# Two transformer blocks on eight cores: loads on one queue, epsilon on VectorE, an unsplit last MLP group, and new orders for every engine

## The chip, the cores and the metric

The kernel runs on all 8 cores of one Trainium2 chip. Its time is the device time of the slowest core in microseconds (us), and a figure for a kernel is the median of its runs. The profile and the trace are those of one execution, taken on its slowest core. In the profile PE is TensorE, PEld TensorE's weight load, DVE is VectorE, ACT is ScalarE, POOL is GpSimd and SP is SyncE, which here only issues DMAs.

## The reference, cut to what matters

`x` is (4, 512, 256) and the context (4, 64, 192). Each batch goes through two blocks; both have 16 heads of 16.

```python
def L0(x, y):                                   # block 0
    q, (k, v) = ln(x) @ Wq, ln(y) @ Wkv          # cross-attention to the context
    x = x + softmax_attention(q, k, v) @ Wproj + bproj
    return x + gelu(ln(x) @ W1 + b1) @ W2 + b2   # 256 -> 1024 -> 256, exact gelu

def L1(x, ctx):                                 # block 1: every weight is fake-quantized
    fq = lambda w: (clip(round(w / delta) + zp, 0, 255) - zp) * delta   # delta, zp from min and max of w
    x = x + self_attention(ln(x))                # q1, k1, v1, o1
    x = x + cross_attention(ln(x), ctx)          # q2, k2, v2, o2
    hidden, gate = split(ln(x) @ fq(ff1_w).T + ff1_b)
    return x + (hidden * gelu_tanh(gate)) @ fq(ff2_w).T + ff2_b

# ln: (x - mean) / sqrt(var + 1e-5), then a gain and a bias
```

## The kernel before

Two cores share a batch, and each delivers 256 of its 512 rows. Self-attention in block 1 needs the keys of all 512, so a core computes block 0 for both halves; the second half's steps carry a prime in the orders below (`q:xa:0'`). Rows lie on the 128 partitions, two tiles to a half. All weights and activations stay in SBUF, and the results of TensorE go through eight PSUM banks.

**Steps and their names.** `xa` is the cross-attention of block 0, `sa` the self-attention, `xb` the cross-attention of block 1. `ctx` transposes the context, `ck` and `cv` make its keys and values, `q` the queries. `max` computes scores for the row maxima alone, VectorE reduces them, `neg` brings their negative into the form in which it can be added by a matmul; `kq` and `exp` then make the shifted scores, ScalarE the exponentials, `val` the products with the values, `out1` and `out2` transposes of the result and `out3` the output projection. `a1`, `a3`, `b1`, `b2` and `b3` are the layer norms: statistics on VectorE (`ln`, lines 1584 and 1586), epsilon and the power -1/2 on GpSimd (lines 952 and 955, both in `power`), the normalization on VectorE (`lz`, line 1591), the transposes on TensorE (`lt`, line 1119), and gain and bias on ScalarE and VectorE. `lb` on GpSimd (line 983) adds the bias of the following step to the rows, after `lz`, and for `b1` to `b3` after the split into high and low halves too.

Products that need more precision than the fast fp32r matmul gives are made from such halves: ScalarE rounds to fp32r (`hhi`, `hid`), VectorE or GpSimd subtract to get the rest (`hlo`, line 997, in the first MLP on GpSimd). The first MLP is `mlp0:m`, the gelu on ScalarE, and `down0:m`, in eight groups m of 128 hidden columns; the second is `mlp1:m`, gelu of the gate on ScalarE (line 1504), the multiply on VectorE (line 1721), `hid:m` on ScalarE (line 1509) and on VectorE (line 1726), `down1:m` on TensorE (line 1334), and `acc1` on VectorE (line 1715).

**Quantization.** The weights of block 1 come as they are. VectorE scans them for their extremes in 20 pieces (`stats`, lines 1739 and 1741), GpSimd computes scales from these (`scal`), ScalarE makes levels (`level`, line 1453) and GpSimd rounds them to integers (`int:0` to `int:19`, line 1004). The matmuls use the integers. The tile in which the second MLP's hidden values are kept lies over that of earlier levels, so that ScalarE's first gelu of it waits until the last integer is made.

**What sets the order.** Each engine runs its steps in the order of a table of names, `SEQUENCE`, one entry for each engine, and waits on semaphores in between. The tables were made ahead of time by a search over a model of the kernel, with tables of durations, delays and arrival times. Where in that model TensorE would stand idle, the kernel puts filler: `warm:n`, n fp32 matmuls of the 128x128 identity into a free bank (line 1070; each shows as two records in the trace). The start is filled with 23.

**Loads.** Loads go out in the order of `FIRST`: SP issues all but three, which `BY_ACT_QUEUE` gives to ScalarE's queue: the context, which is loaded twice, onto partitions 0 to 63 and 64 to 127, and the keys' and values' weights of `xa`, `k0` and `v0`.

## Time and profile before

| what | before |
|---|---|
| time, three runs | 156.91, 156.23, 155.89 us; median 156.23 |
| the profiled execution | 155.57 us, span on its slowest core 153.8 us |
| spans of the eight cores | 152.6 to 153.8 us |
| busy: PE, DVE, ACT, POOL | 95%, 75%, 64%, 45% of the span |
| DMA | 10.05 MB, most of it before 37 us |
| filler on PE | 174 records, 27.5 us |

"Busy" of PE includes the filler, which is why the table has it apart. 1.8 us of the profiled execution lie outside its span.

### The profile page before, as it was taken

Reading aid. Unit: us, or ns where it says so; the run is one execution under the profiler, and the core shown is the slowest. Engines: PE = TensorE matmul, PEld = TensorE weight load, DVE = VectorE, ACT = ScalarE, POOL = GpSimd, SP = SyncE. Lnnn points to the kernel's source line nnn. Section 1 sums busy time; section 2 is a strip of 40 time slices with the busy share of each in tenths; the row PEclk is TensorE's granted clock in tenths of the full one; section 3 lists DMA queues with packets and bytes.
Section 4 is the critical chain, followed back from the end, with each engine's and each line's share of the span. In section 5 each row is a group of like instructions: output and inputs, shape, how many; then the busy total and the mean of one; then the engine's idle time right before and its main releaser. Section 6 shows DMA issues by size and latency. Waiting matters only on the chain.

```text
span 153.8 us, 3589 instructions; the slowest of 8 cores (152.6 to 153.8 us)
## 1 busy us (share of the span) xinstructions
PE 146.1 (95%) x1300; PEld 123.1 (80%) x1300; DVE 115.2 (75%) x259; ACT 97.7 (64%) x185; POOL 69.7 (45%) x132
## 2 busy tenths in 40 slices
PE   5989999999999999999999989999999999999990
PEld 5978576877899998899888876565688878889990
DVE  5658979999999998969999998971056752772772
ACT  2131159981786859999998999999811266434840
POOL 7302425495498989966777800000003960127000
PEclk9999999999999999999999999999999999999999
DMA  4899999971000000000000000000000000000002
GB/s 129 134 281 311 322 316 321 335 292 60 4 2 0 0 0 4 0 0 4 0 2 0 4 0 0 2 4 0 4 0 0 0 4 0 4 0 0 0 4 70
DMA packets 3105, 10.05 MB, mean 65 GB/s; under 512 B 464, under 2 KB 1360, under 8 KB 2448
## 3 DMA queue, kind: packets, MB, share of 16 engines
q1 hardware_dynamic: 2704, 9.33, 18.8%
q10 hardware_dynamic: 384, 0.49, 2.1%
q8 instruction: 11, 0.18, 0.5%
q14 instruction: 6, 0.05, 0.1%
HBM read 9.56 MB, written 0.26 MB: 64 GB/s over the span
## 4 chain that ended last, share of the span: by engine, by line
PE 69%; POOL 11%; DVE 8%; DMA 6%; issue 2%; ACTq 1%; ACT 1%; DVEq 0%; POOLq 0%
PE banks L1060 22%; PE banks L1070 7%; DMA w<-in_w_dram 6%; PE banks L1244 5%; POOL hid_lo L997 5%; PE banks L1231 5%; PE banks L1165 4%; PE banks L1206 4%; PE banks L1178 4%; PE banks L1310 3%; PE banks L1334 3%; PE banks L1119 3%; PE banks L1259 2%; PE banks L1269 2%; PE banks L1278 2%
## 5 line engine op out<-in xcount | busy, mean ns | idle before, releaser
L1070 PE MATMUL banks<-ident 128*128 128x128 f32 x174 | 27.5, 302 | 1.6 <-POOL ident L941 1.6
L1070 PEld LDWEIGHTS banks<-ident 128*128 128x128 f32 x174 | 24.3, 211 | 3.6 <-POOL ident L941 1.6
L952 POOL TENSOR_SCALAR vareps<-meanvar 128x2 f32<-128x2 f32 (+1 forms) x10 | 2.0, 197 | 43.9 <-DVE meanvar L1586 43.6
L1630 DVE TENSOR_REDUCE negmax_of<-banks 128x4 f32<-128x1024 f32 x16 | 19.2, 1221 | 0.5 <-PE banks L1165 0.2
L983 POOL TENSOR_TENSOR xs<-xs,rows 128x256 f32<-128x256 f32 x16 | 11.6, 741 | 11.7 <-DVE lo_b L1604 4.6
L1476 ACT ACTIVATE probs<-banks 128x1024 f32<-128x1024 f32 x16 | 15.6, 1026 | 0.4 <-PE banks L1206 0.2
L1741 DVE TENSOR_REDUCE ext<-raw 128x1 f32<-128x512 f32 (+1 forms) x20 | 13.2, 671 | 0.9 <-DMA raw<-in_w_dram 0.9
L991 POOL TENSOR_TENSOR w_lo<-w,w_hi 128x512 fp32r<-128x512 f32 x8 | 10.1, 1281 | 6.8 <-ACT w_hi L1363 6.8
L1739 DVE TENSOR_REDUCE ext<-raw 128x1 f32<-128x512 f32 (+1 forms) x20 | 12.9, 670 | 0.0
L997 POOL TENSOR_TENSOR hid_lo<-hid,hid_hi 128x256 fp32r<-128x256 f32 x16 | 11.5, 750 | 0.0
L1453 ACT ACTIVATE lev_kv<-raw,qs 128x512 int16<-128x512 f32 x12 | 8.4, 717 | 2.1 <-POOL qs L1053 2.0
L1004 POOL TENSOR_SCALAR ints<-lev_kv,qs 128x512 fp32r<-128x512 int16 x12 | 9.2, 771 | 0.8 <-ACT lev_kv L1453 0.8
L1310 PE MATMUL banks<-w_hi,hid_hi 128*128 128x256 f32 x32 | 9.5, 295 | 0.0
L1060 PE MATMUL banks<-hi_a,w_hi 128*128 128x256 f32 x32 | 9.2, 286 | 0.0
L1060 PE MATMUL banks<-lo_a,w_hi 128*128 128x256 f32 x32 | 9.1, 283 | 0.0
L1060 PE MATMUL banks<-hi_a,w_lo 128*128 128x256 f32 x32 | 9.1, 283 | 0.0
L1310 PE MATMUL banks<-w_lo,hid_hi 128*128 128x256 f32 x32 | 9.0, 283 | 0.0
L1310 PE MATMUL banks<-w_hi,hid_lo 128*128 128x256 f32 x32 | 9.0, 282 | 0.0
L1492 ACT ACTIVATE hid<-banks,vec 128x256 f32<-128x256 f32 x16 | 7.2, 472 | 2.8 <-PE banks L1060 2.8
L1244 PE MATMUL banks<-probs,vx 128*32 128x256 f32 x128 | 9.0, 387 | 0.0
L1389 ACT ACTIVATE full_b<-banks,vec 128x256 f32<-128x256 f32 (+1 forms) x8 | 3.9, 508 | 7.9 <-PE banks L1119 7.9
L1060 PE MATMUL banks<-hi_b,wide_k 128*128 128x256 f32 x32 | 8.1, 292 | 0.0
(222 smaller groups left out, 423.7 us busy)
## 6 DMA issues: line engine op xcount, KB each, us to landing
raw<-in_w_dram SPq DMA_DIRECT2D x3, 1024.0 KB, 24.3
raw<-in_w_dram SPq DMA_DIRECT2D x4, 512.0 KB, 15.6
w<-in_w_dram SPq DMA_DIRECT2D x2, 1024.0 KB, 16.7
rows<-in_rows_dram SPq DMA_DIRECT2D x1, 640.0 KB, 13.7
xs<-in_x_dram SPq DMA_DIRECT2D x2, 256.0 KB, 6.8
w<-in_w_dram SPq DMA_DIRECT2D x2, 256.0 KB, 6.8
w<-in_w_dram ACTq DMA_DIRECT2D x2, 192.0 KB, 9.0
out_dram<-xs SPq DMA_DIRECT2D x2, 128.0 KB, 2.2
```

The lines of the kernel that those rows point to most:

```text
L983: nc.gpsimd.tensor_tensor(xs[:, T * b + t, :], xs[:, T * b + t, :], rows[:, r, :], ALU.add).then_inc(S(f"biased{b}"), 1)
L991: nc.gpsimd.tensor_tensor(w_lo[:, o:o + ROUND], raw, w_hi[:, o:o + ROUND].bitcast(F32), ALU.subtract).then_inc(S("w_split"), 1)
L997: nc.gpsimd.tensor_tensor(hid0_lo[b][:, m, :], hid0[b][:, m, :], hid0_hi[b][:, m, :].bitcast(F32), ALU.subtract).then_inc(S("hid0_lo"), 1)
L1004: nc.gpsimd.tensor_scalar(ints1[:, o:o + ROUND], levels(int(rest[0])), qs[:, 4, i:i + 1], qs[:, 3, i:i + 1], ALU.min, ALU.max).then_inc(S( ...
L1060: last = nc.tensor.matmul(out_, lhs, rhs, start=(i == 0), stop=(i == len(pairs) - 1))
L1070: nc.tensor.matmul(o[:, 0:WARM_N], ident[:], ident[:, 0:WARM_N], start=True, stop=True)
L1244: mm = nc.tensor.matmul(bank(pv)[VW * j:VW * j + VW, 0:Q], vx[:, kt, h * VS:h * VS + VW], probs[:, (KT * qd + kt) % NP, j % 2 * 2 + j // 2 ...
L1310: mm = nc.tensor.matmul(o[:, t * D:t * D + D], lhs, rhs, start=(m == 0 and t == 0 and i == 0), stop=(m == M - 1 and i == 2), skip_group_ch ...
L1476: nc.scalar.activation(dst, o, ACT.Exp, scale=SCALE).then_inc(release(key), 1)
L1630: nc.vector.tensor_reduce(negmax_of[:, g, t, 4 * qd:4 * qd + 4].rearrange("p (h par) -> p par h", par=2), o.rearrange("p par (h k) -> p pa ...
L1739: nc.vector.tensor_reduce(ext[0:p_, c_max:c_max + 1], raw, AX.X, ALU.max).then_inc(S(which), 1)
L1741: nc.vector.tensor_reduce(ext[0:p_, c_min:c_min + 1], raw, AX.X, ALU.min, negate=True).then_inc(S(which), 1)
```

## The change

Six things change together. (1) `k0` and `v0` go to SP's queue, in a new order; the context is loaded once, onto 64 partitions, and doubled when ScalarE copies it out of PSUM; `x` is loaded with two neighbouring rows to a partition, 2 KB in one piece, and the output is stored to match. (2) Epsilon is added by VectorE, tile by tile, behind the statistics; GpSimd only takes the power. (3) The normalization `lz` of `a1` is done by ScalarE, with a shift that VectorE computes from the mean (`lm`). (4) The last group of the second MLP, m = 7, isn't split into halves: its `hid:7` on ScalarE and on VectorE go, and `down1:7`, four fp32r matmuls, becomes `last1:0` and `last1:1`, one fp32 matmul each. (5) The sum of the second MLP takes two banks, one for each tile, so that `acc1` and the store of tile 0 can start when `last1:0` is done. (6) The model's numbers for GpSimd, VectorE and the arrival of loads are others, the share and the least length of filler too, and all the orders have been searched again; the sizes of the fillers come out of that.

```diff
-FIRST = ("x0", "ctx", "vec", "k0", "q", "v0", "x1", "proj", "w1_2", "rows", "w1_0", "w2", "w1_3", "w1", "w1_1",
+FIRST = ("x0", "vec", "ctx", "q", "k0", "v0", "x1", "proj", "w1_2", "rows", "w1_0", "w2", "w1_3", "w1", "w1_1",
-BY_ACT_QUEUE = ("ctx", "k0", "v0")
+BY_ACT_QUEUE = ("ctx",)
+LZ_BY_ACT = ['a1']
-WARM_SHARE = 0.85
-WARM_LEAST = 0.45
+WARM_SHARE = 0.95
+WARM_LEAST = 0.5
...
-                            "(t p) d -> p t d", p=128)).then_inc(S(f"{what}_loaded"), 16)
+                            "(p t) d -> p t d", t=T)).then_inc(S(f"{what}_loaded"), 16)
...
-                pool.wait_ge(ready, n)
-                nc.gpsimd.tensor_scalar(eps, var, EPS, 1.0, ALU.add, ALU.mult).then_inc(S("vareps"), 1)
-                return nc.gpsimd.tensor_tensor(out_, eps, half[:, 0:eps.shape[1]], ALU.pow)
+                return nc.gpsimd.tensor_tensor(out_, var, half[0:var.shape[0], 0:var.shape[1]], ALU.pow)
...
+                    dve.wait_ge(S(f"mean{b}"), T * k + t + 1)
+                    nc.vector.tensor_scalar(vareps[b][:, t:t + 1], meanvar[b][:, t, 1:2], EPS, None, ALU.add).then_inc(
+                        S(f"vareps{b}"), 1)
+                elif name == "lm":
+                    nc.vector.scalar_tensor_tensor(out=shift[b][:, at_], in0=meanvar[b][:, at_, 0], scalar=-1.0,
+                                                   in1=rstd[b][:, at_], op0=ALU.mult, op1=ALU.mult).then_inc(
...
+                elif name == "lz":
+                        nc.scalar.activation(rowz[n, b][:, t, :], xs[:, T * b + t, :], ACT.Identity, bias=shift[b][:, t:t + 1],
+                                             scale=rstd[b][:, t:t + 1]).then_inc(S(f"rowz{b}"), 1)
...
+                elif name == "last1":
+                    t, acc = int(rest[0]), ("acc1", 0)
+                    drained(pe, (f"mlp1:{M - 1}", 0))
+                    nc.tensor.matmul(bank(acc)[:, t, 0:D], hid1[:, M - 1, t * 128:t * 128 + 128],
+                                     weight("ff2", M - 1, 0, D), start=False, stop=True,
+                                     skip_group_check=True).then_inc(done(acc) if t else S("acc1_first"), 1)
```

One line of the tables, GpSimd's last, shows how they differ:

```diff
-        lb:b2:1 int:17 ln:b3:0 ln:b3:1 lb:b3:0 int:18 int:19 lb:b3:1
+        ln:b3:0 int:16 ln:b3:1 lb:b3:0 int:17 int:18 int:19 lb:b3:1
```

TensorE at the start of the program, before: filler, both contexts' transposes, `lt:a1:0`, `ck:xa`, `q:xa:0`, filler, four `max`, `lt:a1:0'`.

```order
L1070 MATMUL banks<-ident 128x128 x23
L1080 MATMUL banks<-ident,ctx_z 96x128 x2
L1080 MATMUL banks<-ident,ctx_rows 96x128 x2
L1119 MATMUL banks<-ident,rowz_a_134 128x128 x4
L1060 MATMUL banks<-ctx_t_xa,w_50 128x64 x4
L1060 MATMUL banks<-full_a_135,w_50 128x256 x4
L1070 MATMUL banks<-ident 128x128 x3
L1178 MATMUL banks<-kcb_xa,qx_xa_140 128x256 x8
L1119 MATMUL banks<-ident,rowz_a_148 128x128 x4
```

The same place after; lines are ten further on (1080 is the filler, 1090 the context, 1129 the transposes, 1070 the products, 1188 the maxima).

```order
L1080 MATMUL banks<-ident 128x128 x24
L1090 MATMUL banks<-ident,ctx_z 96x64 x2
L1129 MATMUL banks<-ident,rowz_a_136 128x128 x4
L1080 MATMUL banks<-ident 128x128 x2
L1070 MATMUL banks<-ctx_t_xa,w_50 128x64 x4
L1070 MATMUL banks<-full_a_137,w_50 128x256 x4
L1070 MATMUL banks<-w_50,ctx_t_xa 128x256 x2
L1188 MATMUL banks<-kcb_xa,qx_xa_142 128x256 x8
L1090 MATMUL banks<-ident,ctx_rows 96x64 x2
L1129 MATMUL banks<-ident,rowz_a_150 128x128 x4
```

The product `cv` (`w` and `ctx_t_xa`) moved to where the three fillers were, the second context's transposes moved behind the maxima, and two fillers stand ahead of `ck`.

GpSimd at the end of the program, before: the last norm's additions and powers, the bias additions `lb:b3` (line 983) and the last integers (line 1004).

```order
L1004 TENSOR_SCALAR ints_59<-lev_kv,qs 128x512
L952 TENSOR_SCALAR vareps_114<-meanvar_112 128x1
L955 TENSOR_TENSOR rstd_116<-vareps_114,half 128x1
...
L983 TENSOR_TENSOR xs<-xs,rows 128x256
L1004 TENSOR_SCALAR ints_59<-lev_kv,qs 128x512 x2
```

And after, from the last power but one on (964 is the power, 993 the bias addition, 1014 the integers).

```order
L964 TENSOR_TENSOR rstd_116<-vareps_114,half 128x1
L1014 TENSOR_SCALAR ints_59<-lev_kv,qs 128x512
...
L993 TENSOR_TENSOR xs<-xs,rows 128x256
L1014 TENSOR_SCALAR ints_59<-lev_kv,qs 128x512 x3
```

One integer stands between the powers, and three instead of two behind the first bias addition.

ScalarE in the second MLP, before: the gelus (line 1504) and the high halves `hid` (line 1509).

```order
L1504 ACTIVATE hid_55<-banks,vec,qs 128x256 x3
L1509 CAST hid_hi<-hid_55 128x256
L1504 ACTIVATE hid_55<-banks,vec,qs 128x256
L1509 CAST hid_hi<-hid_55 128x256 x2
L1504 ACTIVATE hid_55<-banks,vec,qs 128x256 x3
...
L1509 CAST hid_hi<-hid_55 128x256 x4
```

And after (1525 the gelus, 1530 the high halves).

```order
L1525 ACTIVATE hid_55<-banks,vec,qs 128x256
L1530 CAST hid_hi<-hid_55 128x256
L1525 ACTIVATE hid_55<-banks,vec,qs 128x256 x3
L1530 CAST hid_hi<-hid_55 128x256 x3
...
```

The first high half moved ahead of the second gelu; of the eight gelus the last now ends the row, with nothing behind it. On TensorE the last order is `down1:0` to `down1:6`, `last1:0`, `last1:1`, as the groups are numbered; VectorE's is `mlp1:0 mlp1:2 mlp1:1 mlp1:3 hid:0 hid:2 mlp1:6 hid:1 hid:3 mlp1:5 mlp1:4 hid:5 hid:4 mlp1:7 hid:6 acc1:0 acc1:1`. In the first MLP the last `down0` group of the first half, `down0:7`, stood behind 18 of TensorE's 32 groups of `mlp0` and `down0` and now stands behind 22; between it and `lt:b1:0` stood seven groups and now stand five, behind that six and now four.

## Rows read from the trace of the kernel before

**Rows 1.** The profile's page: header, the chain's shares by engine, the filler's group.

```profile
span 153.8 us, 3589 instructions; the slowest of 8 cores (152.6 to 153.8 us)
...
PE 69%; POOL 11%; DVE 8%; DMA 6%; issue 2%; ACTq 1%; ACT 1%; DVEq 0%; POOLq 0%
...
L1070 PE MATMUL banks<-ident 128*128 128x128 f32 x174 | 27.5, 302 | 1.6 <-POOL ident L941 1.6
```

**Rows 2.** The timeline of the start: start, length, engine, line, operation, count, [idle before].

```profile
1.55 7.84 PE L1070 MATMUL banks<-ident 128*128 128x128 f32 x46 [1.55 <-POOL ident L941]
...
9.72 0.80 ACT L1369 ACTIVATE ctx_t_xa<-banks,vec 96x128 f32<-96x128 f32 x2 [5.20 <-PE banks L1080]
...
10.92 1.08 PE L1060 MATMUL banks<-ctx_t_xa,w 96*128 96x64 f32 x8 [0.65 <-DMA w<-in_w_dram]
...
19.49 1.89 PE L1060 MATMUL banks<-full_a,w 128*128 128x256 f32 x8
```

**Rows 3.** The chain of work that ended last, at the start: start, length, what.

```profile
1.94 8.85 DMA w<-in_w_dram
...
13.78 0.67 PE banks L1070 x6
```

**Rows 4.** Busy time in three stretches (PE, PEld, DVE, ACT, POOL, clock, DMA, GB/s).

```profile
0.00:9.20 9.20, 7.65 (x46) 7.65 (x47) 5.93 (x22) 1.49 (x2) 4.68 (x17) 1.00 0.71 144
...
19.50:31.20 11.70, 11.68 (x114) 8.44 (x112) 10.21 (x21) 9.62 (x20) 4.95 (x6) 1.00 0.98 324
...
40.50:66.30 25.80, 25.42 (x205) 24.56 (x206) 24.18 (x51) 20.43 (x47) 23.32 (x48) 1.00 0.01 2
```

**Rows 5.** The timeline of VectorE in the cross-attention of block 0, two scans.

```profile
20.28 0.69 DVE L1741 TENSOR_REDUCE ext<-raw 128x1 f32<-128x512 f32 x1 [0.91 <-DMA raw<-in_w_dram]
...
30.23 1.27 DVE L1739 TENSOR_REDUCE ext<-raw 128x1 f32<-128x512 f32 x2
```

**Rows 6.** The timeline of VectorE and GpSimd around norm `b1` in the first MLP.

```profile
55.24 0.76 DVE L1710 TENSOR_TENSOR xs<-banks,xs 128x256 f32<-128x256 f32 x2
...
56.90 0.18 DVE L1586 BATCH_NORM_AGGREGATE meanvar<-six 128x2 f32<-128x6 f32 x1
...
58.75 1.62 DVE L1591 TENSOR_SCALAR rowz_b<-xs,meanvar,rstd 128x256 f32<-128x256 f32 x2 [0.51 <-POOL rstd L955]
...
57.66 0.19 POOL L952 TENSOR_SCALAR vareps<-meanvar 128x2 f32<-128x2 f32 x1
57.99 0.72 POOL L955 TENSOR_TENSOR rstd<-vareps,half 128x2 f32<-128x2 f32 x1
58.71 0.77 POOL L1004 TENSOR_SCALAR ints<-lev_kv,qs 128x512 fp32r<-128x512 int16 x1
```

**Rows 7.** The timeline of VectorE while GpSimd is idle: a small operation, a normalization.

```profile
2.02 0.15 DVE L1533 TENSOR_SCALAR lower<-lower 128x1 f32<-128x1 f32 x1
...
14.33 0.73 DVE L1591 TENSOR_SCALAR rowz_a<-xs,meanvar,rstd 128x256 f32<-128x256 f32 x2
```

**Rows 8.** The chain: one group of the first MLP, the second context's keys, the end.

```profile
61.08 0.71 PE banks L1310 x6
...
89.53 0.41 DVE kcb_xb L1568
...
146.19 3.94 PE banks L1334 x32
```

**Rows 9.** The timeline of GpSimd, ScalarE and VectorE in the second MLP.

```profile
139.07 1.52 POOL L1004 TENSOR_SCALAR ints<-lev_kv,qs 128x512 fp32r<-128x512 int16 x2
...
140.69 1.48 ACT L1504 ACTIVATE hid<-banks,vec,qs 128x256 f32<-128x256 f32 x3 [3.05 <-POOL ints L1004]
...
141.35 1.40 DVE L1721 SCALAR_TENSOR_TENSOR hid<-banks,ffb,hid 128x256 f32<-128x256 f32 x3 [3.18 <-ACT hid L1504]
...
146.69 1.54 ACT L1509 CAST hid_hi<-hid 128x256 fp32r<-128x256 f32 x4
...
147.40 1.42 DVE L1726 TENSOR_TENSOR hid_lo<-hid,hid_hi 128x256 fp32r<-128x256 f32 x4
...
150.22 0.88 DVE L1715 SCALAR_TENSOR_TENSOR xs<-banks,prods,xs 128x256 f32<-128x256 f32 x2 [1.40 <-PE banks L1334]
```

More of the change, by code:

```diff
@@ L423, in mlp1 @@
             add(DVE_, st, 0, dve_us(Q), [(ACT_, st, 0)], free=[(st, 0)])
+            if m == M - 1:
+                for t in range(T):
+                    add(PE, f"last1:{t}", 0, F4, [(DVE_, st, 0), (PE, f"down1:{m - 1}", 0)] + ([(PE, "last1:0", 0)] if t else []))
+                break
             add(ACT_, f"hid:{m}", 0, act_us(Q) + 0.045, [(DVE_, st, 0)])
@@ L426, in mlp1 @@
             add(PE, f"down1:{m}", 0, 2 * F2, [(DVE_, f"hid:{m}", 0), weights("ff2")] +
-                ([(PE, f"down1:{m - 1}", 0)] if m else []), claim=[] if m else [("acc1", 0)])
-        add(DVE_, "acc1", 0, 2 * dve_us(D), [(PE, f"down1:{M - 1}", 0)] +
-            [(POOL_, f"lb:b3:{c}", 0) for c in range(len(sets("b3")))], free=[("acc1", 0)])
-        add(SP_, "store", 0, 0.1, [(DVE_, "acc1", 0)])
+                ([(PE, f"down1:{m - 1}", 0)] if m else []), claim=[] if m else pair("acc1", 0))
+        for t in range(T):
+            add(DVE_, f"acc1:{t}", 0, dve_us(D), [(PE, f"last1:{t}", 0), (POOL_, f"lb:b3:{set_of('b3', t)}", 0)],
+                free=pair("acc1", 0), behind=[(DVE_, "acc1:0", 0)] if t else [])
+        add(SP_, "store", 0, 0.1, [(DVE_, f"acc1:{T - 1}", 0)])
     add(ACT_, "table:start", 0, 2.4)
@@ L754, in program @@
     rstd = [new(f"rstd{b}", [128, T]) for b in range(G)]
+    shift = [new(f"shift{b}", [128, T]) for b in range(G)]
     half = new("half", [128, T])
@@ L1711, in _ @@
                 elif name == "acc1":
-                    dve.wait_ge(S("biased0"), T * (NORMS["b3"] + 1))
-                    o = filled(dve, key)
-                    for t in range(T):
-                        nc.vector.scalar_tensor_tensor(out=xs[:, t, :], in0=o[:, t * D:t * D + D], scalar=prods[:, 2:3],
-                                                       in1=xs[:, t, :], op0=ALU.mult, op1=ALU.add).then_inc(S("x_out"), 1)
+                    t, acc = int(rest[0]), ("acc1", 0)
+                    dve.wait_ge(S("biased0"), T * NORMS["b3"] + t + 1)
+                    if t:
+                        o = filled(dve, acc)
+                    else:
+                        dve.wait_ge(S("acc1_first"), 1)
+                        o = bank(acc)
+                    nc.vector.scalar_tensor_tensor(out=xs[:, t, :], in0=o[:, t, 0:D], scalar=prods[:, 2:3],
+                                                   in1=xs[:, t, :], op0=ALU.mult, op1=ALU.add).then_inc(S("x_out"), 1)
                 elif name == "mlp1":
```

191 lines of the change are left out of this document (101 added, 90 removed).

## Prediction

> **What bounds the kernel now.** I read the page first. The span is 153.8 us on core 5, the slowest of eight (152.6 to 153.8); the profiled run took 155.57 us, so 1.8 us lie around the span, and this run is 0.66 us under the median of the three shown, 156.23. TensorE holds 69% of the chain that ended last, GpSimd 11%, VectorE 8%, and 27.5 us of TensorE's busy time are filler, matmuls of the identity at line 1070 that make nothing [rows 1]. So "TensorE is 95% busy" does not mean that TensorE is the bound everywhere: filler stands just where TensorE waits for somebody. Next I read the start in the timeline. 46 filler records run from 1.55 to 9.39 us, the key product of the first cross-attention starts at 10.92, the query product of the second 256 rows at 19.49 [rows 2]. The chain lays the start to the load of `k0`, which lands at 10.79 on this core [rows 3]; but `ctx_t`, the product's other input, begins at 9.72 behind the filler and ends at 10.52 [rows 2], so the load is late by only some 0.3 us, and the filler comes next. From there I took the kernel in stages: the cross-attention bound by VectorE, the first MLP by TensorE, GpSimd and VectorE together, the self-attention by TensorE and ScalarE, and a tail that TensorE bounds. The start of core 5 passes to its end nearly unchanged, since each later stage waits for the one before.
>
> **Start and loads.** `k0` and `v0` go to SP's queue and come behind `x0`, the vectors and `q` there; `ctx` comes once instead of twice. There `k0` stands fourth; on the other queue it was asked for at 1.94 and landed at 10.79 [rows 3]. No row shows what it takes behind `q`; its 192 KB are asked for at about the same time as before, so 10.79 is the upper bound, and I estimate 8 to 9, ahead of `ctx_t`. Then the filler sets the start. It grows by one matmul (two records): at full clock six records take 0.67 us [rows 3], so +0.22. The transposes of the second context leave this place (two of four). Against the 0.3 us of the late `k0` I take +0.1 in all; the bounds are -0.5 (the load's whole lateness on the cores where it is worst) and +0.3. The DMA engines are the same sixteen whoever asks them: in the first 9.2 us they were busy for 71% of the time on average [rows 4], so one line instead of two cannot bring all of the loads forward.
> The Trainium skill says so too ("DMA: Bandwidth & Descriptors", Issuing engines are not separate DMA queues): DMAs issued by several engines end on the same 16 engines, and more issuers only save issuing time; by it the move gives no bandwidth and the gain in this step is nought.
> Behind the first query product the value product `cv` (four records of the query product's form, which takes 1.89 us for eight [rows 2], so 0.95) takes the place of six filler records (0.67 us [rows 3]), and no longer stands between the two query products: **-0.5** up to the second query product, -1.0 where `x1` had been late, 0 if the maxima on VectorE set the pace.
>
> **Cross-attention.** Between the sums for the first maxima and the last output of the first half, VectorE does thirteen scans of the quantized weights' extremes instead of twelve; two take 1.27 us, and VectorE is busy 10.21 of the 11.7 us from 19.5 on [rows 4, 5]: **+0.6**. The two first scans are now of `w1_0`, eleventh in the line of loads, where they were of the ninth: a scan already waited 0.91 us for its load at 20.28 [rows 5]. With the order changed such a wait can vanish or come ahead of the maxima: 0 to +1.5.
>
> **Epsilon.** GpSimd's addition takes 0.19 us, and the power starts 0.33 us after it (57.66 and 57.99 [rows 6]); this goes off GpSimd at every norm. VectorE gets a small operation per tile; its nearest row, a 128x1 TENSOR_SCALAR, shows 0.15 us [rows 7]. A norm over two tiles with one power so trades 0.33 for 0.3, and the addition of the first tile lies before the second tile's statistics. For norm a3, on the path, I take +0.2; for b2 and b3, which take their power per tile, -0.1 each. The first norm a1 moves to ScalarE, which is idle before the context: nought, within 0.3 either way, as the filler covers it.
> Here a row speaks against the change. The same normalization, two 128x256 operations, takes 0.73 us with GpSimd idle [rows 7] and 1.62 us while GpSimd works on an integer rounding of 0.77 us [rows 6]. VectorE's small additions for a3 and b1 now run while GpSimd is at such work, so each could take up to 0.77 us; four of them give at most +3.
> The Trainium skill states the reason ("SBUF — State Buffer", Who interferes with whom): some VectorE forms, among them tensor_scalar, can take a port pair shared with GpSimd, and who starts first holds it for the whole instruction. By it the addition waits for the running GpSimd operation; the rows above agree for the normalization, and none shows the small form beside GpSimd.
>
> **First MLP.** TensorE is busy 25.42 of 25.8 us [rows 4]. Its work stays the same; what counts is where it stands idle. The last down group of the first half now comes later, and five groups of 0.71 us [rows 8], 3.6 us, stand between it and the transposes of b1. The chain that must fit under them is: sum, statistics and mean, 1.84 in all (55.24 to 57.08), power (0.72), normalization (1.62 beside GpSimd) [rows 6]: 1.84 + 0.72 + 1.62 = 4.2, and up to 5.1 with GpSimd's running operation ahead of the power. So 0.6 to 1.5 us stand open. GpSimd gives back 0.33 us per norm; but only four groups instead of six stand behind b1's transposes, to cover their eviction and split ahead of self-attention's keys. I take **+0.6**, bounds -0.3 (the additions gone and nothing late) and +1.1.
>
> **Self-attention and second cross-attention.** `ck:xb` goes behind two evictions of keys that self-attention waits for; its piece of 0.41 us was in the chain [rows 8]; a level operation leaves ScalarE's run of exponentials. Filler grows here by some two matmuls, 0.22 us each [rows 3]. Sum **-0.3** (-0.7 to +0.3). Around the outputs, b2 and b3 three more filler matmuls are in the order; what they cost is their 0.22 us less what TensorE would have waited: **+0.3** (-0.2 to +0.6), with the epsilon's two times -0.1 in it.
>
> **Tail.** ScalarE's first gelu of the second MLP waits for all integers of GpSimd: it starts at 140.69, 0.1 us after the last of them [rows 9]. Before, two roundings (1.52 us from 139.07 [rows 9]) stood behind the bias addition; now three do. The bias addition waits for the split of the normalized rows, so the third cannot go ahead of it: +0.76, and the gelus start at 141.45. What follows, by the new order: gelu 0.49 each, multiply on VectorE 0.47 (starting 0.66 after the gelu), rounding to the high half on ScalarE 0.385, low half on VectorE 0.355 [rows 9]. `hid:0` on ScalarE now stands right behind the first gelu and waits for its multiply, until 142.6; gelus 2, 1, 3 to 144.5; three high halves to 145.65; gelus 6, 4, 5 to 147.1; `hid:6`, 5, 4 to 148.95, each behind its multiply; gelu 7 to 149.5; multiply 7 to 150.1, `hid:6`'s low half to 150.45. TensorE, until now never short of work from 146.19 (3.94 us for eight groups [rows 8]), waits for the last low half; then one group 0.49, and two fp32 matmuls of 256 columns, each two records of 0.236 (1.89 for eight at 19.49 [rows 2]), 0.94 instead of 0.49: to 151.9. The second `acc1`, of the form of the multiply, ends at 152.4. Before, the last one ended at 150.22 + 0.88 = 151.1 [rows 9], when both still came after all matmuls; so the first is hidden now, which is in the number. That is +1.3 with every wait as reckoned, +0.5 if the rounding found room ahead of the bias addition, +0.1 if the group left unsplit frees ScalarE and VectorE in time. I take **+1.1**.
>
> **Sum.** 0.1 - 0.5 + 0.6 + 0.2 + 0.6 - 0.3 + 0.3 + 1.1 = +2.1. On the profiled run, 157.7; on the median, 158.3; I say 158.0. The largest terms are those with a rival sign: start, first MLP and tail.
>
> **Rivals.** *The start pays and the tail absorbs* (faster): the start gives -0.3, `cv` -1.0 as `x1` is early on every core, VectorE's extra scan hides in the wait for TensorE, b1's chain fits (-0.3), self-attention -0.5, tail +0.1. Sum -2.0, 154.3. For it: filler can be replaced without loss wherever it stands, and 27.5 us of it are there; the unsplit group takes a rounding and a subtraction off two busy engines. Against it: VectorE without gaps in the cross-attention. It decides if `cv`'s new place brings the second query product to under 18.7 us. *All cancels*: as forecast, but the tail +0.5 and b1's chain under cover: +0.3 to +0.9, 156.7. *GpSimd holds VectorE* (slower, by the rule on ports): four additions at 0.4 on average beside GpSimd, +1.6 on the sum, 159.7. *The loads do nothing*: the filler sets the start, so nothing shows of the first line of the change; that is already in the forecast (+0.1 there).
>
> **How the numbers follow.** About 1% (1.6 us) is what a measurement of this kernel can tell from no change, so the bounds are 154.7 and 157.8. Forecast 0.50 (own range 157.2 to 158.8; 0.35 of it beyond 157.8), all cancels 0.20, start pays 0.20 (0.18 under 154.7), GpSimd holds 0.10. Slower 0.35 + 0.10 = 0.45; faster 0.18; the same 0.37. The range for 8 in 10 goes from 154.8, which leaves out most of the start's rival, to 160.0, where the port's rival ends.
>
> **What would show it.** Start: key product at about 11.0 on most cores, not waiting for `k0`; second query product 0.4 to 0.5 earlier. Last output of the first half no earlier than before. Epsilon's additions on VectorE 0.15, or 0.4 and more beside GpSimd. A gap on TensorE of 0.6 or more ahead of b1's transposes. First gelu of the tail 3.1 us or more after the first second-MLP matmul (before 2.4), and gaps on TensorE among the down groups. The forecast is wrong if the tail shows no gap, or if VectorE comes to the last output of the first half half a microsecond early.

## The result: the changed kernel is slower

| | before | after |
|---|---|---|
| median of four runs | 156.06 us (155.82 to 156.91) | 158.49 us (157.17 to 159.04) |
| ratio | | 1.0139, 95% interval 1.0093 to 1.0184 |
| the profiled execution, its span | 155.57, 153.8 us | 158.88, 157.0 us |
| spans of the eight cores | 152.6 to 153.8 us | 154.5 to 157.0 us |

The forecast was 158.0, slower by more than 1%. First the header and the chain's shares of the changed kernel's page, to be read against [rows 1].

```profile
span 157.0 us, 3622 instructions; the slowest of 8 cores (154.5 to 157.0 us)
...
PE 52%; POOL 14%; DVE 12%; DMA 9%; issue 5%; ACT 3%; SPq 3%; POOLq 1%; DVEq 0%; ACTq 0%
```

TensorE lost a quarter of its share of the chain to GpSimd, VectorE and the loads: the end now hangs on waits that TensorE's work covered before. The cores also lie further apart, by 2.5 instead of 1.2 us.

To see where, I cut every core's timeline at the first TensorE instruction of a step, at the end of the last product of `sa` with the values, and at the end of the last `acc1`, and took the mean over the eight cores. The fourth column is the forecast's term; the last is a kernel of the experiments below (e2), the change's edits but for the normalization of `a1`, with the orders of before.

| from ... to, us | before | after | forecast of the difference | edits, old orders |
|---|---|---|---|---|
| start, key product of `xa` | 10.54 | 10.53 | +0.1 | 10.29 |
| second query product | 8.64 | 8.05 | -0.5 | 8.66 |
| first output product of `xa` | 12.41 | 14.01 | +0.6 | 12.71 |
| first product of the first MLP | 8.31 | 8.18 | +0.2 | 8.73 |
| first keys of `sa` | 25.56 | 26.38 | +0.6 | 24.89 |
| end of the last product of `sa` | 44.86 | 44.39 | -0.3 | 44.94 |
| end of the last `acc1` | 40.13 | 41.65 | +0.3 + 1.1 | 40.09 |
| end of the span | 2.62 | 2.22 | 0 | 2.30 |
| sum | 153.07 | 155.40 | +2.1 | 152.62 |

**Start.** The timeline of the slowest core, against [rows 2]:

```profile
1.55 8.37 PE L1080 MATMUL banks<-ident 128*128 128x128 f32 x48 [1.55 <-POOL ident L955]
9.85 0.31 PE L1090 MATMUL banks<-ident,ctx_z 64*96 64x64 f32 x2
...
11.12 1.10 PE L1070 MATMUL banks<-ctx_t_xa,w 96*128 96x64 f32 x8
```

The filler runs without a gap into the context's transposes, and the key product waits for no load any more. The second context and the late `k0` are gone from here, yet the mean start stands where it was.

**Cross-attention.** VectorE waits for the bytes of a scan, first on core 6 in the timeline, then the waits of VectorE on core 1 (who waited for whom: us in total, times, longest):

```profile
20.38 0.69 DVE L1776 TENSOR_REDUCE ext<-raw 128x1 f32<-128x512 f32 x1 [1.36 <-DMA raw<-in_w_dram]
```

```profile
DVE ext L1776 <- DMA raw<-in_w_dram: 1.9, 1, 1.9
```

[rows 5] had such a wait of 0.91 on core 5; three of eight cores waited then, 0.2 us in the mean of all. Now seven wait, 0.8 us in the mean. The load `w1_0`, for which these two wait, landed between 17.8 and 20.4 us on the eight cores of this one execution.

**First MLP.** VectorE, GpSimd and TensorE around norm `b1` on core 6, against [rows 6]:

```profile
61.13 0.15 DVE L1611 TENSOR_SCALAR vareps<-meanvar 128x1 f32<-128x1 f32 x1
...
63.27 1.54 DVE L1624 TENSOR_SCALAR rowz_b<-xs,meanvar,rstd 128x256 f32<-128x256 f32 x2 [0.65 <-POOL rstd L964]
...
61.12 1.43 POOL L1007 TENSOR_TENSOR hid_lo<-hid,hid_hi 128x256 fp32r<-128x256 f32 x2
62.50 0.73 POOL L964 TENSOR_TENSOR rstd<-vareps,half 128x2 f32<-128x2 f32 x1
...
64.86 0.66 PE L1129 MATMUL banks<-ident,rowz_b 128*128 128x128 f32 x4 [1.20 <-DVE rowz_b L1624]
```

The gap on TensorE ahead of `b1`'s transposes is 1.20 us; before it was 0.24, on core 5:

```profile
60.42 0.66 PE L1119 MATMUL banks<-ident,rowz_b 128*128 128x128 f32 x4 [0.24 <-DVE rowz_b L1591]
```

The addition of epsilon takes 0.15 us beside a GpSimd subtraction. The power waits for the second tile's addition, which ends at 62.02, and then 0.48 us more for GpSimd's subtractions.

**Tail.** GpSimd, ScalarE, VectorE, TensorE and SP in the second MLP on core 6, against [rows 9]:

```profile
141.03 0.73 POOL L993 TENSOR_TENSOR xs<-xs,rows 128x256 f32<-128x256 f32 x1 [2.50 <-DVE lo_b L1637]
141.75 2.27 POOL L1014 TENSOR_SCALAR ints<-lev_kv,qs 128x512 fp32r<-128x512 int16 x3
...
144.11 0.56 ACT L1525 ACTIVATE hid<-banks,vec,qs 128x256 f32<-128x256 f32 x1 [3.79 <-POOL ints L1014]
145.30 0.41 ACT L1530 CAST hid_hi<-hid 128x256 fp32r<-128x256 f32 x1 [0.62 <-DVE hid L1758]
...
144.78 0.48 DVE L1758 SCALAR_TENSOR_TENSOR hid<-banks,ffb,hid 128x256 f32<-128x256 f32 x1 [3.92 <-ACT hid L1525]
...
151.67 0.36 PE L1344 MATMUL banks<-ints,hid_hi 128*128 128x256 f32 x1 [0.36 <-DVE hid_lo L1763]
...
153.18 1.03 PE L1351 MATMUL banks<-ints,hid 128*128 128x256 f32 x4
...
153.88 0.92 DVE L1752 SCALAR_TENSOR_TENSOR xs<-banks,prods,xs 128x256 f32<-128x256 f32 x2 [1.43 <-PE banks L1351]
```

The first gelu waits for three integers and starts 3.08 us after the bias addition's start at 141.03, where it was 2.34 (140.69 in [rows 9], and 138.35 for the addition of before, in the fence below); the first high half waits 0.62 us for the multiply; TensorE waits 0.36 for a low half among the down groups.

```profile
138.35 0.74 POOL L983 TENSOR_TENSOR xs<-xs,rows 128x256 f32<-128x256 f32 x1 [2.50 <-DVE lo_b L1604]
```

### The profile page after: what moved, and what is told of

Its sections match the earlier page's. It is cut to its first block, busy times and chain, and to the rows that moved or that the text cites. A ratio compares the mean times of both kernels' runs of the same rounds, so it can differ in the third digit from the quotient of the medians.

```text
span 157.0 us, 3622 instructions; the slowest of 8 cores (154.5 to 157.0 us)
## 1 busy us (share of the span) xinstructions
PE 148.3 (94%) x1312; PEld 124.2 (79%) x1312; DVE 114.2 (73%) x273; ACT 100.6 (64%) x188; POOL 67.9 (43%) x121
## 4 chain that ended last, share of the span: by engine, by line
PE 52%; POOL 14%; DVE 12%; DMA 9%; issue 5%; ACT 3%; SPq 3%; POOLq 1%; DVEq 0%; ACTq 0%
PE banks L1070 12%; DMA raw<-in_w_dram 9%; PE banks L1080 7%; POOL hid_lo L1007 6%; PE banks L1254 5%; PE banks L1216 4%; PE banks L1241 4%; PE banks L1188 3%; PE banks L1175 3%; PE banks L1279 2%; PE banks L1269 2%; POOL ints L1014 2%; PE banks L1320 2%; DVE hid L1758 2%; DVE negmax_of L1663 2%
## 5 line engine op out<-in xcount | busy, mean ns | idle before, releaser
L1080 PE MATMUL banks<-ident 128*128 128x128 f32 x186 | 28.8, 302 | 1.6 <-POOL ident L955 1.6
L964 POOL TENSOR_TENSOR rstd<-vareps,half 128x2 f32<-128x2 f32 (+1 forms) x10 | 6.6, 659 | 52.5 <-DVE vareps L1611 52.4
L1080 PEld LDWEIGHTS banks<-ident 128*128 128x128 f32 x186 | 25.7, 212 | 3.7 <-POOL ident L955 1.6
```

What stands on the lines that cost most here:

```text
L1080: nc.tensor.matmul(o[:, 0:WARM_N], ident[:], ident[:, 0:WARM_N], start=True, stop=True)
```

## The experiments

Two theories stand against each other. **The orders**: the loss lies in the new orders, at three places, and the edits are free or better. **The edits**: epsilon on VectorE, the fp32 group or the loads cost, and the orders are neutral. e1 to e4 ran on one chip, e5 to e8 on a second and e9 to e12 on a third, each set beside runs of the kernel before on its chip (medians 156.81, 156.71 and 158.25 us), to which the ratios refer. Stage lengths are means over eight cores, as above.

**e1: the integers early.**

```diff
-        ln:b3:0 int:16 ln:b3:1 lb:b3:0 int:17 int:18 int:19 lb:b3:1
+        int:16 int:17 int:18 int:19 ln:b3:0 ln:b3:1 lb:b3:0 lb:b3:1
```

> The changed kernel, but GpSimd makes the last four integers right behind lb:b2:1, in its idle time before the norm b3; nothing else moves. If the wait for the third integer is what costs in the tail: the first gelu of the second MLP starts right behind its gate product, some 2.5 us earlier than now, TensorE has no gap between its groups from the first second-MLP product to the last one, and the last acc1 comes 0.8 to 0.9 us earlier after the end of self-attention; the time is 0.7 to 1.0 us under the changed kernel's, 157.6. Rival, that the new order of ScalarE and VectorE (a high half right behind the first gelu) or the fp32 matmuls of the unsplit group set the tail: the gelus start earlier, but the gaps on TensorE stay and the end moves by 0.2 us at most.

157.37 us, ratio 1.0057 (1.0014 to 1.0099). From the end of `sa`'s output to the last `acc1` 35.76 us; the changed kernel took 36.70, the one before 35.41. The first gelu on its slowest core, then the chain's end:

```profile
141.44 0.57 ACT L1527 ACTIVATE hid<-banks,vec,qs 128x256 f32<-128x256 f32 x1 [1.94 <-PE banks L1072]
```

```profile
140.45 7.68 PE banks L1072 x64
148.12 3.44 PE banks L1346 x28
151.56 0.45 PE banks L1353 x2
```

The gelu now waits for its product, and the chain is TensorE without a gap. The 0.94 us are the forecast's "room ahead of the bias addition", and the wait for the integers is shown to be their cause, as GpSimd's order is all that differs. From the first product of the second MLP to the last `acc1` it takes 12.81 us, as in the kernel before (13.76 in the changed one), so the new order of ScalarE and VectorE costs nothing there once they start in time. The 0.35 us that are left to the kernel before lie ahead of that product (22.94 against 22.60), where two more filler matmuls stand (68 records against 64).

**e2: the edits with the orders of before.** The four tables are the old ones, with the names that the edits need; the filler is given in numbers as it was, less four matmuls that found no free bank. The normalization of `a1` goes back to VectorE with its order. The first two lines of the diff are against the changed kernel, the last two against the tables of before.

```diff
-LZ_BY_ACT = ['a1']
+LZ_BY_ACT = []
...
-        mlp1:5 mlp1:6 down1:0 ... down1:6 down1:7
+        mlp1:5 mlp1:6 down1:0 ... down1:6 last1:0 last1:1
```

> The changed kernel with all its edits (loads in one line, epsilon on VectorE, unsplit last group, two banks of the last sum) but one, a1's normalization, which is on VectorE again, and with the orders and the filler of the kernel before. If the loss is in the new orders: from the first MLP's first product to the first keys of self-attention 25.5 us (now 26.2 to 26.5), from the second query product to the first MLP 20.5 (now 21.5 to 22), tail without gaps, with the fp32 group +0.45, the first acc1 hidden -0.4 and the earlier store -0.5; time 155.2 to 156.2, no slower than the kernel before. Rival, that the edits themselves cost, epsilon on VectorE above all: the stages keep the lengths that they have now, and the time stays over 157.3.

155.16 us, ratio 0.9895 (0.9824 to 0.9965): faster than before, so the theory of the edits falls and that of the orders stands. Its stages are in the table above. The orders, with the filler and the one edit that went back with them, make the difference of 2.8 us in the mean span (155.40 less 152.62): the way to the first output product 1.3, the first MLP 1.5, the way from the end of `sa` to the last `acc1` 1.6, and the start 0.2, against 0.6 won ahead of the second query product, 0.6 ahead of the first MLP, 0.6 in `sa` and 0.1 at the end. (The 0.2 at the start is about one filler matmul, 24 there instead of 23, but executions scatter as much: e1, e3, e5, e9 and e10, with the new start, have 10.4 to 10.8, and e6, e7 and e8, with the old one, 10.0 to 10.4.) The expected gain came in part: the first MLP did better than expected (24.89), the tail did not gain 0.4 (40.09 against 40.13), the last stage 0.3 (2.30 against 2.62). In the tail the two edits cancel: from the first product of the second MLP TensorE's last matmul ends after 12.22 us instead of 11.83, with the unsplit group, and the last `acc1` after 12.81 in both kernels, since the first one no longer comes after all matmuls. On its slowest core VectorE waited for the load of `w1_0`, and TensorE barely for `b1`; VectorE's waits, then TensorE's timeline:

```profile
DVE ext L1788 <- DMA raw<-in_w_dram: 2.8, 1, 2.8
```

```profile
61.20 0.66 PE L1139 MATMUL banks<-ident,rowz_b 128*128 128x128 f32 x4 [0.24 <-DVE rowz_b L1634]
```

**e3: the scans of `w1_0` later.**

```diff
-        stats:0:0 stats:0:1 nlow:xa:0 stats:4:0 q:xa:0' stats:4:1 stats:5:1
+        stats:4:0 stats:4:1 nlow:xa:0 stats:5:1 q:xa:0' stats:0:0 stats:0:1
```

> The changed kernel, but VectorE scans the two pieces of k2 and of v2 that landed earlier ahead of the second step of neg, and the two pieces of w1_0 only behind the second half's query copy. If w1_0's late landing holds VectorE: on the cores where the shifted scores of the first cross-attention now start 11 to 11.5 us after the key product, they start 9.9 after it as on the others, the cores differ by under 1.6 us at the end instead of 2.5, and the time is 0.5 to 1.1 us under the changed kernel's. Rival, that the wait only moves to the next place where those pieces are scanned: the shifted scores start earlier, but the first MLP's first product does not, and the time stays within 0.3 us.

158.27 us, ratio 1.0097 (1.0048 to 1.0146). All cores have their shifted scores 1.85 us after the query product, but the way to the first output product is 14.05 us, as long as in the changed kernel (14.01): the wait moved to the next scan whose bytes were late. The rival was right. VectorE's waits on core 7:

```profile
DVE ext L1780 <- DMA raw<-in_w_dram: 2.5, 1, 2.5
```

**e4: five fillers fewer at the start.**

```diff
+            if not busy:
+                n -= 5
```

> The changed kernel with five filler matmuls fewer at the start (19 instead of 24), and one more ahead of the first key product. If the filler sets the start and VectorE's scans of w1_0 the rest: the key product starts 0.9 to 1.1 us earlier, on every core, since context, k0 and q are there by 8.8; but the shifted scores wait for w1_0 on more cores, and the first MLP starts only 0 to 0.5 us earlier; time -0.3. Rival A, that a start passes to the end unchanged: time -1.0. Rival B, that the start is not set by filler but by the normalized context: the key product moves by under 0.3 us.

159.08 us, ratio 1.0134 (1.006 to 1.0207). The key product came at 9.40 in the mean, 1.1 us earlier; the way from the second query product to the first output product grew from 14.01 to 15.29. Most of the gain went to waits for loads, 1.8 us in the mean where it was 0.8; on core 2:

```profile
DVE ext L1778 <- DMA raw<-in_w_dram: 2.9, 1, 2.9
```

The rest went to TensorE's clock. On cores 1 and 2, with the longest waits, TensorE stood idle for 2.4 and 2.5 us behind VectorE, and its granted clock then fell to half, 1.2 GHz, for 3.4 us. Less the waits for loads this stage took 14.3 us on these two cores and 13.1 to 13.4 on the others, and they end last, at 157.7 and 157.3 us against 155.8 at most. Two stretches of core 1, with the columns of [rows 4]:

```profile
18.40:21.60 3.20, 1.21 (x6) 0.73 (x4) 1.34 (x3) 0.37 (x1) 0.00 (x0) 1.00 1.01 292
21.60:25.00 3.40, 3.01 (x18) 2.58 (x18) 2.90 (x6) 1.70 (x3) 0.14 (x1) 0.50 1.00 325
```

So the filler does set the start, and the start isn't worth anything while the scans wait for bytes. The time, 159.08 against 158.49, is no lower.

**e5: `w1_0` ahead of the bias rows.**

```diff
-         "w1_2", "rows", "w1_0", "w2"
+         "w1_2", "w1_0", "rows", "w2"
```

> The changed kernel with one pair of loads exchanged: w1_0 goes out ahead of the bias rows (640 KB) instead of behind them; orders and filler as in the changed kernel. If VectorE's scans wait for w1_0's bytes: these land some 2 us earlier, the shifted scores of the first cross-attention start 1.85 us after the second query product on all cores, from that product to the last output of the first half it takes 13.1 to 13.6 us instead of 14.0 on average, and the time is 0.5 to 1.0 us under the changed kernel's. Rival, that the next loads that the scans want are late as well: the wait goes further down the line, 13.9 to 14.1 us stay, the time too.

158.22 us, ratio 1.0094 (1.0055 to 1.0132), 14.09 us to the first output product. The wait ahead of the shifted scores is gone on all cores, and VectorE waits further down, up to 2.1 us. The rival was right again: one load's place doesn't help, the scans as a whole run ahead of the loads.

**e6: epsilon on GpSimd again, in e2.**

```diff
+EPS_BY_POOL = ('a1', 'a3', 'b1', 'b2', 'b3')
...
+                        nc.gpsimd.tensor_scalar(vareps[b][:, at_], meanvar[b][:, at_, 1], EPS, 1.0, ALU.add, ALU.mult).then_inc(
```

> The kernel with the old orders and the change's edits (the second run above), with one edit undone: epsilon is added by GpSimd again for the five norms (VectorE still adds the context's). If epsilon on VectorE is worth what the stages of that run say: from the last output of the first half to the first MLP 8.3 us (with it 8.73), from there to the first keys 25.5 (with it 24.89), 35.4 from the output of self-attention to the last sum; in all 0.25 us slower than that run, 155.4. Rival, that the first MLP's gain there comes from loads or from the filler that fell away: 24.9 stays, and the time is 0.4 us faster than that run.

156.02 us, ratio 0.9968 (0.9932 to 1.0004). 8.38 us to the first MLP, 25.58 in it, 35.76 from `sa`'s output to the last `acc1`; with epsilon on VectorE (e2) 8.73, 24.89 and 35.37. In the first two stages together epsilon on VectorE is worth 0.34 us. Of the 0.39 us in the third only 0.05 lie ahead of the second MLP, where the norms `b2` and `b3` are (22.61 against 22.56); the rest is at the very end, where the second `acc1` starts late in e6, on every core, after an idle time that no wait explains:

```profile
150.91 0.48 DVE L1769 SCALAR_TENSOR_TENSOR xs<-banks,prods,xs 128x256 f32<-128x256 f32 x1 [0.30 <-issue]
```

In e2 it follows the first at once. So these 0.35 us aren't shown to be epsilon's. With it on GpSimd the other edits are the same as before within what can be measured. Why norm a3 pays for epsilon on VectorE stands in that engine's timeline, first with the addition (e2), then without (e6):

```profile
36.13 0.18 DVE L1619 BATCH_NORM_AGGREGATE meanvar<-six 128x2 f32<-128x6 f32 x1
36.35 0.15 DVE L1621 TENSOR_SCALAR vareps<-meanvar 128x1 f32<-128x1 f32 x1
36.42 0.42 DVE L1617 BATCH_NORM_STATS2 six<-xs 128x6 f32<-128x256 f32 x1
```

```profile
34.97 0.18 DVE L1625 BATCH_NORM_AGGREGATE meanvar<-six 128x2 f32<-128x6 f32 x1
35.06 0.40 DVE L1623 BATCH_NORM_STATS2 six<-xs 128x6 f32<-128x256 f32 x1
```

The statistics of the next tile start 0.29 us after the mean with the addition and 0.09 without: the addition waits for the mean to be written, 0.22, and is then short. Two tiles make 0.4.

**e7: e2 with `w1_0` ahead of the bias rows.** The diff is that of e5.

> The kernel with the old orders and the change's edits, and w1_0 loaded ahead of the bias rows. If a wait for w1_0 of up to 2.8 us on one core made that run's slowest core: all cores take 1.8 us from the second query product to the shifted scores, the spans lie within 0.9 us of each other, the time is 0.5 to 1.2 us under that run's, 154.2. Rival, that the start's spread decides: the time within 0.3 us of it.

155.02 us, ratio 0.9886 (0.9798 to 0.9975). Of VectorE's waits for scans one is left, 1.4 us on one core, and the spans lie within 1.4 us, 151.6 to 153.0; the time is e2's.

**e8: the new order for self-attention alone.** As e7, and the tables from the first keys to the last product of `sa` are the change's; two pieces of TensorE's:

```diff
-        k:sa:3 q:sa:1 k:sa:0 q:sa:0 q:sa:2 max:sa:0:1:0 q:sa:3 max:sa:0:0:0 max:sa:0:0:1 lt:b1:0' v:sa max:sa:0:1:1
-        max:sa:0:2:1 cv:xb ck:xb max:sa:0:2:0 max:sa:0:3:0 k:sa:0' k:sa:3' max:sa:0:3:1 max:sa:1:0:1 k:sa:2'
...
+        k:sa:2 q:sa:1 k:sa:0 q:sa:0 q:sa:2 max:sa:0:1:0 lt:b1:0' max:sa:0:0:0 q:sa:3 max:sa:0:0:1 cv:xb max:sa:0:1:1
+        max:sa:0:2:1 max:sa:0:2:0 max:sa:0:3:0 k:sa:0' max:sa:0:3:1 v:sa k:sa:2' k:sa:3' max:sa:1:0:1 max:sa:1:0:0
```

> As the run before, and from the first keys of self-attention to its last product the change's orders, behind it the old ones again. If the new order is better there: from the first keys to the last product 44.4 us instead of 44.95, all other stages as in the run before, time 0.4 to 0.6 us under it. Rival, that this stage's gain only comes because its start is late (more work done ahead of it): 44.9 and no gain.

155.22 us, ratio 0.9957 (0.9922 to 0.9993). The stage took 45.03 us (26.18 to the first exponential, 18.85 behind it), where e7 took 44.94: no gain. So the 0.5 us that the changed kernel gains in this stage aren't the order's own; that they need what stands ahead of it to be late, as the rival has it, fits but wasn't tried by itself.

**e9: two scans moved behind the outputs.**

```diff
-        max:xa:1:0' stats:7:1 max:xa:0:1' max:xa:0:0' max:xa:1:1' stats:6:1 neg:xa:0'
+        max:xa:1:0' max:xa:0:1' max:xa:0:0' max:xa:1:1' neg:xa:0'
...
+        out1:xa:1 stats:7:1 stats:6:1
```

> The changed kernel with two of VectorE's scans, those of w1_3's weights, moved from between the second half's maxima to behind the two output evictions of the first half; the count up to the last output stays thirteen. If what costs in the cross-attention is the number of scans between the first shift and the second (seven, five in the orders before), not the count up to the output: from the first shifted scores to the last output of the first half 10.4 to 10.8 us on cores that wait for no load (now 11.45 to 11.78), the time 0.8 to 1.2 us under the changed kernel's. Rival, that the count decides: 11.5 to 11.8 stays, as the scans then stand right ahead of the output.

159.75 us, ratio 1.0111 (1.001 to 1.0211). The way to the first output product took 13.79 us, that from there to the first MLP 0.9 longer (9.08): TensorE now waits for VectorE there, which is behind by the two scans. TensorE's waits on the slowest core:

```profile
PE banks L1298 <- DVE o_rows_xa L1730: 1.1, 1, 1.1
```

The theory falls: the 0.2 us by which the first way got shorter are loads. Less the mean wait for loads (0.56, in the changed kernel 0.78) it's 13.2 us in both. From the first shifted scores to the first output product core 7, which waited for no load, took 11.31 us instead of 11.45, so the rival's number nearly held, but not for its reason: the two scans no longer stand ahead of that output. There VectorE now waits:

```profile
DVE neg_t_xa L1722 <- ACT neg_t_xa L1457: 0.9, 1, 0.9
```

What it waits for, the second shift, hangs on TensorE, which runs through this stretch of core 7 without a wait and with three filler matmuls (six records) ahead of that step; the kernel before has one, behind it. The chains of the changed kernel on core 7 and of the kernel before on core 1, both without a wait for a load, show the filler:

```profile
25.56 0.86 PE banks L1080 x6
```

```profile
26.36 0.22 PE banks L1070 x2
```

So neither the count nor the place of the scans sets the way to the first output product once the bytes are there; behind it they count.

**e10: one integer behind `b1`'s power.**

```diff
-        hlo:6' int:1 hlo:2' hlo:4' ln:b1:0 hlo:5'
+        hlo:6' hlo:2' hlo:4' ln:b1:0 int:1 hlo:5'
...
-        hhi:4' wide:k1:1 mlp0:5' hhi:5' wide:k1:0 level:2 lt:b1:0 lh:b1:0
+        hhi:4' mlp0:5' hhi:5' level:2 lt:b1:0 lh:b1:0 wide:k1:1 wide:k1:0
```

> The changed kernel with one integer of GpSimd, that of k1, moved from ahead of two low halves and b1's power to right behind that power, and ScalarE's two copies of k1 moved behind its part of b1's eviction. If GpSimd's queue ahead of b1's power costs the first MLP: the power starts 0.5 us earlier, right behind the mean, TensorE waits for b1's rows 0.6 instead of 1.2 us, and from the first MLP's first product to the first keys it takes 25.6 to 25.9 us instead of 26.4; time -0.6. Rival, that the sum of the first half simply comes too late in TensorE's order, with too little work behind it: TensorE's wait moves to the next step and 26.2 or more stays.

159.27 us, ratio 1.0104 (1.003 to 1.0179). The first MLP got longer, 27.14 us. GpSimd's power and TensorE's two waits on the slowest core:

```profile
61.33 0.72 POOL L974 TENSOR_TENSOR rstd<-vareps,half 128x2 f32<-128x2 f32 x1 [0.46 <-DVE vareps L1621]
```

```profile
63.74 0.66 PE L1139 MATMUL banks<-ident,rowz_b 128*128 128x128 f32 x4 [1.45 <-DVE rowz_b L1634]
...
68.57 0.39 PE L1080 MATMUL banks<-hi_b,wide_k 128*128 128x256 f32 x1 [0.92 <-DVE xs L1753]
```

The power no longer waits for GpSimd's queue, and the transposes come 22.3 us after the MLP's first product (63.74 less 41.45) instead of 22.8 (64.86 less 42.07): the 0.5 us of the theory. But TensorE still waits 1.45 us there, as it too came earlier, and then 0.92 us for the second half's sum, ahead of the keys. The queue was half of the matter at most. That the last down group stands too late in the new order, so that the work behind it doesn't cover the norm, as the rival has it, fits; no run moved that group alone. The moved copies of `k1` are in that run too, so the 0.92 us aren't laid to one of them.

**e11: e7 with 18 fillers at the start.** **e12: and a3's epsilon on GpSimd.** The last line of the diff is e12's alone.

```diff
-FILL = {('ctx:xa', 0): 23,
+FILL = {('ctx:xa', 0): 18,
...
+EPS_BY_POOL = ('a3',)
```

> The kernel with the old orders, the change's edits and w1_0 ahead of the bias rows, with 18 instead of 23 filler matmuls at the start. If a start passes on where VectorE waits for no load: key product 1.0 us earlier, at 9.0 to 9.9, the stages behind it as in that kernel, time 153.9 to 154.4 instead of 155.0. Rival, as with the changed orders: the gain is given back to the loads further on, the stage up to the first output is 0.8 us or more longer, time within 0.3 us.

> As the run before, and epsilon of norm a3 added by GpSimd again, where VectorE has no time to spare. If the 0.42 us that the step from the last output to the first MLP gained in length came from VectorE's additions: 8.3 to 8.4 us there instead of 8.73, the first MLP still 24.9, time another 0.35 us lower. Rival, that the first MLP's start is then early for GpSimd: 8.35 there, but 25.2 in the first MLP, and nothing gained.

155.87 us, ratio 0.9888 (0.9796 to 0.9981), and 155.92 us, ratio 0.9888 (0.976 to 1.0016): both are e7 again. In e11 the key product came 0.7 us earlier (9.62 against 10.36), the way from there to the first output product 0.6 us later (21.75 against 21.12), waiting for `x1` and for scans. In e12 the step to the first MLP shrank to 8.40 and the first MLP grew to 25.11. Both rivals were right in kind, though e11 gave back 0.6 us where 0.8 or more was reckoned. VectorE's waits in e11 on core 7:

```profile
DVE ext L1788 <- DMA raw<-in_w_dram: 1.6, 1, 1.6
```

The versions that beat the kernel before are e2, e7, e8 and e11; among themselves they can't be told apart. e11's gain is the weakest: its time is the highest of the four, and its ratio refers to the third chip, where the kernel before took 158.25 us.

## Why the prediction was right, and where it missed

The sign and the size were right: 158.0 forecast, 158.49 measured, and the mean span grew by 2.3 us where the terms sum to 2.1. That the sum fits so closely is in part luck: the cross-attention came 1.0 over its term and the first MLP and the tail 0.3 together, while the end, norm a3, the self-attention, the start and `cv` came 1.1 under theirs. Term by term:

- **Start, +0.1**: 0.0. The landing of `k0`, at 8.3 us in the mean (before at 9.6), ceased to matter and the filler set the start, as argued; e4 shows the filler's part by itself. The sign "about 11.0 on most cores" held on three of eight; I had read the start off core 5, where it was 10.92, and the mean before was 10.54. What I didn't see is that an earlier start would have been worth nothing (e4, e11).
- **`cv`, -0.5**: -0.6.
- **Cross-attention, +0.6**: +1.6. This is the term that missed, in two steps. The wait for `w1_0` was only given as a bound, 0 to 1.5, and left out of the value taken. The waits for loads grew by 0.6 us in the mean, and were 1.4 and 1.9 us on the two cores that end last. The slowest core is one of those, which is why the time grew by more than the cores with a good load did. The other 1.0 was forecast as 0.6 and put to VectorE's thirteenth scan. Less the waits for loads the way takes 13.2 us in the changed kernel and also in e1 and e10, whose order is the same up to there and whose waits were 1.05 and 0.43 in the mean; before it was 12.2. Thirteen against twelve is the count from `nlow:xa:0`, VectorE's second step of `neg`, to the sums of the output projection; up to the evictions that the first output product needs it's seven against five, and in e9, with five, it still takes 13.2. So on this way the scans aren't the bound. On a core without a wait for loads (core 7) TensorE runs there without a gap, with two filler matmuls more than before, 0.64 us longer in the chain; what makes the whole 1.0 stays open.
- **Epsilon at a3, +0.2**: with the old orders +0.35 (e6 to e2), with the new ones the stage is 0.13 shorter. The price was a dependent step's delay and not the addition's 0.15 us; that the new order hides it wasn't tried by itself. **b2 and b3, -0.1 each**: -0.05 for both (e6 to e2).
- **First MLP, +0.6**: +0.8, the sum of -0.7 from epsilon (e6 to e2), twice what the forecast gave it, and +1.5 from the order (e2 to after). The mechanism named, too little work behind the last down group, fits the gap of 1.20 us where 0.6 to 1.5 was forecast; e10 shows GpSimd's queue to be a part of it, and the rest is argued. (The 5.1 us of its longest chain are more than its rows sum to: 4.2 and 0.77 make 4.9.)
- **Self-attention, -0.3**: -0.5; e8 shows that it isn't the order's own gain.
- **Outputs and tail, +0.3 and +1.1**: +1.5 together. The second MLP is 0.95 of it, and that's the wait for the integers (e1): the first gelu comes 3.09 us after the first product instead of 2.41, in the mean. The half microsecond laid to the fp32 group isn't there, as the hidden first `acc1` gives it back (e2). The other 0.57 lie ahead of the second MLP, where the three more fillers are; no run took them out.
- **End, nothing**: -0.4. I had no term for the stores; the span ends 2.2 us after the last `acc1` instead of 2.6. The stores take less time from issue to landing (the last column, first before, then after):

```profile
out_dram<-xs SPq DMA_DIRECT2D x2, 128.0 KB, 2.2
```

```profile
out_dram<-xs SPq DMA_DIRECT2D x2, 128.0 KB, 1.8
```

  An earlier first store isn't what does it: it goes out 0.40 us ahead of the end of the last `acc1`, and 0.36 before. Whether the new form of the output's rows does wasn't tried by itself.

Of the rivals, "the loads do nothing" was true of the start as a whole. "GpSimd holds VectorE" was not: the small addition takes 0.15 us beside a GpSimd subtraction, as it does alone [rows 7], and of all 128 on the changed kernel's eight cores, 48 of them beside a running GpSimd operation, none took more than 0.16. By the Trainium skill ("SBUF — State Buffer", Who interferes with whom) a tensor_scalar can take the shared port pair if its operands meet the conditions; the normalization of 128x256 agrees (1.54 us beside GpSimd, 0.73 alone), the 128x1 form showed no wait.
"Start pays" failed in the cross-attention, where the time won ahead of it went to waits for bytes (e4, e11). Its sign, the second query product under 18.7 us, was met in the mean (18.58, before 19.18) and decided nothing. By the Trainium skill ("DMA: Bandwidth & Descriptors", Issuing engines are not separate DMA queues) the moved loads bring no bandwidth; that `w1_0` landed at 18.8 us in the mean, before at 18.7, agrees.

## What to carry to other kernels

Run a new order and new edits apart before judging either: here the edits with the old orders gained 1%, and the orders found with them lost 2.5%. A searched order is only as good as the waits that its model knows: the model's graph doesn't have the gelu's wait for the last integer, and its table of arrivals has one time for a load, where `w1_0` landed 2.6 us apart on the cores of the changed kernel. Where an engine works through data that is still being loaded, time saved ahead of it comes back as a wait for bytes.

## What was not expected of the hardware

- A 128x1 addition on VectorE that needs the result of the instruction ahead of it, and waits for its semaphore, starts 0.22 us after that one's start, where an independent instruction starts after 0.09 (e2 and e6, above); so a "0.15 us" operation in a chain cost 0.2 us of VectorE a tile.
- GpSimd's power hardly depends on how much it is given; its groups in the changed kernel (the last column is the idle time ahead):

```profile
L964 POOL TENSOR_TENSOR rstd<-vareps,half 128x2 f32<-128x2 f32 x6 | 4.3, 710 | 11.6 <-DVE vareps L1611 11.6
L964 POOL TENSOR_TENSOR rstd<-vareps,half 128x1 f32<-128x1 f32 x4 | 2.3, 583 | 40.9 <-DVE vareps L1611 40.8
```

  Two numbers a partition take 710 ns and one takes 583, so a norm whose tiles take their power apart pays 1166 ns of GpSimd for 710.
- The same load ended a wait on one core of 2.8 us and on six others of none, in one execution (e2), though all cores ask for the same bytes in the same order: `w1_0`, asked for at 4.9 us on core 0 and at 5.0 on core 3, landed there at 15.8 and at 20.8.
- A wait for bytes can cost more than itself: in e4 TensorE's granted clock fell to half for 3.4 us on the two cores on which TensorE had stood idle for 2.4 and 2.5 us, and their stage grew by about 1 us beyond the wait.
